# Mixture-of-experts stage: tile transposes through two PSUM banks in turn, output stored by group and by tile

**Profiler page.** The page is one execution under the profiler, slowest core; times in us unless marked ns, Lnnn a source line. Parts: engine busy times, 40 slices in busy tenths (PEclk is TensorE's granted clock), DMA queues, the critical chain, the costliest instruction groups (busy, mean ns, idle before and its releaser), DMA issues. The chain is left out here.

```text
span 1221.0 us, 18803 instructions
## 1 busy us (share of the span) xinstructions
PE 1076.0 (88%) x6180; PEld 904.8 (74%) x6180; DVE 801.5 (66%) x1816; ACT 521.1 (43%) x1190; POOL 163.9 (13%) x224
## 2 busy tenths in 40 slices
PE   4786799997999879988999977999778989989996
PEld 3664477776888758877888846888657878878886
DVE  5687889876777554457887676776545554655543
ACT  3565444433444454434655513555333423323221
POOL 2221000001111050230000021122115000000000
PEclk9887899999999989989999998999879999999998
DMA  9201010001000000000000050000011211211222
GB/s 292 63 1 37 1 11 1 1 1 69 1 0 0 1 11 1 0 1 1 2 0 0 1 220 1 1 0 1 1 62 49 66 44 53 61 47 50 61 69 70
DMA packets 30278, 41.18 MB, mean 34 GB/s; under 512 B 13520, under 2 KB 19482, under 8 KB 29319
## 3 DMA queue, kind: packets, MB, share of 16 engines
q1 hardware_dynamic: 29341, 39.63, 10.4%
q10 hardware_dynamic: 873, 0.72, 0.2%
HBM read 37.80 MB, written 2.54 MB: 33 GB/s over the span
## 5 line engine op out<-in xcount | busy, mean ns | idle before, releaser
L347 ACT COPY work<-psum 128x256 f32<-128x256 f32 (+2 forms) x256 | 105.0, 433 | 209.1 <-PE psum L336 203.0
L298 POOL TENSOR_TENSOR rstd<-ve,mhalf 128x1 f32<-128x1 f32 x128 | 80.8, 631 | 800.2 <-DVE ve L293 800.2
L336 PE MATMUL psum<-ident,work 128*128 128x128 f32 (+1 forms) x656 | 115.3, 289 | 43.0 <-DVE work L303 10.3
L336 PEld LDWEIGHTS psum<-ident,work 128*128 128x128 f32 (+1 forms) x656 | 79.1, 148 | 73.1 <-issue 14.2
L2040 DVE TENSOR_TENSOR work<-psum,work 128x512 f32<-128x512 f32 x68 | 47.0, 691 | 101.6 <-ACT work L1977 101.5
L1470 PE MATMUL psum<-early,work 128*128 128x352 f32 x256 | 84.9, 489 | 6.7 <-ACT zone L478 4.0
L1910 PE MATMUL psum<-x_hi,ew_hi 128*128 128x512 f32 (+1 forms) x272 | 88.0, 405 | 2.6 <-ACT work L1977 2.6
L1980 ACT CAST h_hi<-work 128x512 fp32r<-128x512 f32 x68 | 42.2, 620 | 110.7 <-DVE work L2045 100.3
L1910 PE MATMUL psum<-x_lo,ew_hi 128*128 128x512 f32 (+1 forms) x272 | 85.5, 396 | 0.0
L1910 PE MATMUL psum<-x_hi,ew_lo 128*128 128x512 f32 (+1 forms) x272 | 84.9, 394 | 0.0
L1920 PE MATMUL psum<-ew_hi,h_hi 128*128 128x256 f32 x272 | 76.6, 281 | 4.2 <-DVE x L2057 3.8
(11 more groups left out here) (253 smaller groups left out, 2537.8 us busy)
## 6 DMA issues: line engine op xcount, KB each, us to landing
work<-expert_shares SPq DMA_DIRECT2D x64, 256.0 KB, 3.2
early<-in_experts_in SPq DMA_DIRECT2D x1, 6528.0 KB, 18.5
x<-in_x_in SPq DMA_DIRECT2D x4, 512.0 KB, 6.7
early<-in_W_in SPq DMA_DIRECT2D x2, 1024.0 KB, 5.9
out_x<-x SPq DMA_DIRECT2D x1, 2048.0 KB, 7.5
early<-in_Wk SPq DMA_DIRECT2D x1, 1024.0 KB, 6.1
early<-in_Wq SPq DMA_DIRECT2D x1, 1024.0 KB, 8.8
zone<-in_Wv SPq DMA_DIRECT2D x1, 1024.0 KB, 14.0
```

The source lines that it names most:

```text
L298: pool.tensor_tensor(rstd[:, slot:slot + 1], ve[:, slot:slot + 1], mhalf[:, 0:1], ALU.pow).then_inc(s["rstd_ready"], 1)
L336: last = pe.transpose(dst[0:rows, at:at + n], src, ident[0:n, 0:n])
L347: act.copy(dst, src).then_inc(s["tr_copied"], 1)
```

**Starting point.**

- time, median of 3 runs: 1223.0 us (1222.43 to 1223.14)
- profiled execution: its time, its span: 1222.84 us, 1221.0 us
- mean granted TensorE clock, share of full: 0.961
- busy: TensorE / VectorE / ScalarE / GpSimd: 1076.0 (88%) / 801.5 (66%) / 521.1 (43%) / 163.9 us (13%)
- store of the output: one of 2048 KB, issue to landing: 7.5 us
- broadcast loads of the shares: 64 of 256 KB, issue to landing: 3.2 us (median)

**Task.**

```python
x = x + tanh(g_ffn[3]) * moe(layernorm(x))

def moe(x):                                     # x: 2048 rows of 256
    logits = l2norm(x) @ l2norm(gate_w).T       # 16 experts
    scores = sigmoid(logits)
    topk_scores, topk_idx = top_k(scores, 8)
    topk_w = topk_scores / sum(topk_scores)
    combine = sum(one_hot(topk_idx, 16) * topk_w[..., None], axis=1)
    g = einsum('nd,edh->neh', x, w_gate)        # hidden size 128
    u = einsum('nd,edh->neh', x, w_up)
    y = einsum('neh,ehd->ned', silu(g) * u, w_down)
    routed = einsum('ned,ne->nd', y, combine)
    shared = silu(x @ sw_gate) * (x @ sw_up) @ sw_down
    return routed + shared
```

**Change tried.** In the mixture stage the four transposes of a group go to banks 5 and 4 in turn (`xt_bank`), and one waits for the last read of PSUM but one instead of the last; the first of a group still waits for all. ScalarE's copy and VectorE's subtraction read the same bank. In the last group the final down product signals after each tile (`y_ready`), and VectorE adds two tiles after two signals and two after four; before, it began after all 12 matmuls. The single store behind the barrier goes; in its place the transfer queue stores group g - 1 (512 KB) in the middle of group g, behind the share loads of unit 8, and the last four tiles one by one (128 KB each) as each is added. The other lines of the diff rename a variable of another stage (`xt_bank` to `x2_bank`) and are left out.

```diff
@@ -275,7 +275,7 @@
                        "nmr_ready", "scaled", "y_ready", "y_read"),
                1: stage_sems("ffn1", *FRONT, "h_ready", "relu_done", "hi_done", "lo_done", "h_used", "x_hi_done", "y_ready", "y_read"),
                2: stage_sems("ffn2", *FRONT, "y_ready", "y_read"),
-               3: stage_sems("moe", *FRONT, "gu_ready", "silu_done", "h_ready", "u_read", "y_read",
+               3: stage_sems("moe", *FRONT, "gu_ready", "silu_done", "h_ready", "u_read", "y_ready", "y_read",
                        "h_done", "hi_done", "h_used", "x_hi_done", "gw_ready",
                        "n2_ready", "rn_ready", "z_ready", "sig_done", "comb_ready")}
 
...
@@ -1867,13 +1867,23 @@
             at = expert_place(e) * EW + which * KD * EH
             return part[:, at:at + D] if which == 2 else part[:, at + k * EH:at + (k + 1) * EH]
 
+        def xt_bank(j):
+
+            return bank[4 + j % 2][:, 0:D]
+
         def moe_tensor(pe):
             s, tr = f_s[3], Count()
 
             def side(g1, e):
 
                 if e in XT_AT:
-                    group_transposes(pe, s, tr, g1 * GT + e - 2, e - 2)
+                    t, j = g1 * GT + e - 2, e - 2
+                    pe.wait_ge(s["xn_ready"], t + 1)
+                    wait(pe, s["tr_copied"], tr.n - min(j, 1))
+                    for k in range(KD):
+                        last = pe.transpose(xt_bank(j)[:, k * P:(k + 1) * P], xn[j % 2][:, k * P:(k + 1) * P], ident[:])
+                    last.then_inc(s["tr_filled"], 1)
+                    tr.up()
                 if e == LG_AT:
                     pe.wait_ge(s["tr_copied"], tr.n)
                     cols = bass.ds(g1 * 512, 512)
...
@@ -1911,7 +1921,7 @@
                                          start=n == 0, stop=n == len(passes) - 1)
                 last.then_inc(s["gu_ready"], 1)
 
-            def down(g, e):
+            def down(g, e, ends=False):
                 pe.wait_ge(s["h_ready"], NU * g + e + 1)
                 if e == 0:
                     wait(pe, s["y_read"], GT * g)
...
@@ -1921,7 +1931,10 @@
                                          h[slot(e)][:, j * P:(j + 1) * P], weights(w, e, 2),
                                          start=e == 0 and j % 2 == 0 and n == 0, stop=e == NE and n == 2,
                                          skip_group_check=True)
-                last.then_inc(s["h_used"], 1)
+                    if ends:
+                        last.then_inc(s["y_ready"], 1)
+                if not ends:
+                    last.then_inc(s["h_used"], 1)
 
             def group(g, front, first=False):
 
...
@@ -1944,7 +1957,7 @@
             looped(pe, [(tr, 7)], G - 2, lambda i: group(i + 1, True))
             group(G - 1, False)
             down(G - 1, NE - 1)
-            down(G - 1, NE)
+            down(G - 1, NE, True)
             end_stage(pe, "pe")
 
         def moe_scalar(act):
...
@@ -1954,7 +1967,7 @@
                 if e in XT_AT:
                     t = g1 * GT + e - 2
                     act.wait_ge(s["tr_filled"], tr.up())
-                    act.copy(x_hi[:, :, bass.ds(t * P, P)], bank[5][:, 0:D].rearrange("p (a b) -> p a b", a=KD)
+                    act.copy(x_hi[:, :, bass.ds(t * P, P)], xt_bank(e - 2).rearrange("p (a b) -> p a b", a=KD)
                              ).then_inc(s["x_hi_done"], 1)
                 if e == LG_AT:
                     act.wait_ge(s["tr_filled"], tr.up())
...
@@ -2004,7 +2017,7 @@
                     t = g1 * GT + e - 3
                     cols = bass.ds(t * P, P)
                     dve.wait_ge(s["x_hi_done"], t + 1)
-                    dve.tensor_tensor(x_lo[:, :, cols], bank[5][:, 0:D].rearrange("p (a b) -> p a b", a=KD),
+                    dve.tensor_tensor(x_lo[:, :, cols], xt_bank(e - 3).rearrange("p (a b) -> p a b", a=KD),
                                       x_hi[:, :, cols].bitcast(F32), ALU.subtract).then_inc(s["tr_copied"], 1)
                 if e <= GT and not (isinstance(g1, int) and g1 == 0 and e < 2):
                     group_front_vector(dve, s, e, g1 * GT)
...
@@ -2050,10 +2063,13 @@
                 dve.tensor_tensor(h_lo[slot(e)][:], hf[e % 2], h_hi[slot(e)][:].bitcast(F32),
                                   ALU.subtract).then_inc(s["h_ready"], 1)
 
-            def residual(g):
-                dve.wait_ge(s["h_used"], NU * g + NU)
+            def residual(g, ends=False):
+                if not ends:
+                    dve.wait_ge(s["h_used"], NU * g + NU)
                 for j in range(GT):
                     t = g * GT + j
+                    if ends:
+                        dve.wait_ge(s["y_ready"], 4 if j // 2 else 2)
                     dve.scalar_tensor_tensor(xt(t), bank[6 + j // 2][:, (j % 2) * D:(j % 2 + 1) * D], tg[:, 7:8],
                                              xt(t), ALU.mult, ALU.add).then_inc(s["y_read"], 1)
 
...
@@ -2068,11 +2084,17 @@
             group(0, True, True)
             looped(dve, [(chain_n, 2 * GT + 2 + 6)], G - 2, lambda i: group(i + 1, True))
             group(G - 1, False)
-            residual(G - 1)
+            residual(G - 1, True)
             end_stage(dve, "dve")
 
         def moe_sync(sp):
             s = f_s[3]
+            o = out.rearrange("(t p) d -> p t d", p=P)
+            xo = x[:].rearrange("p (t d) -> p t d", t=T)
+
+            def store(t, n):
+                sp.wait_ge(s["y_read"], t + n)
+                sp.dma_start(o[:, t:t + n, :], xo[:, t:t + n, :]).then_inc(ld["out"], 16)
 
             for g in range(G):
                 sp.wait_ge(s["tr_copied"], 7 * g + 7)
...
@@ -2084,6 +2106,10 @@
                         sp.wait_ge(s["h_done"], NU * (n // NE) + n % NE + 1)
                     sp.dma_start(share[e % RING], shares[g * NE + e:g * NE + e + 1, :].to_broadcast([P, 512])
                                  ).then_inc(ld[f"share{e % RING}"], 16)
+                    if g and e == NE // 2:
+                        store((g - 1) * GT, GT)
+            for t in range(T - GT, T):
+                store(t, 1)
             end_stage(sp, "sp")
 
         def moe_pool_extra(pool):
...
@@ -2151,9 +2177,7 @@
             for _ in range(2):
                 end_stage(sp, "sp")
             moe_sync(sp)
-            sp.dma_start(out.rearrange("(t p) d -> p t d", p=P),
-                         x[:].rearrange("p (t d) -> p t d", t=T)).then_inc(ld["out"], 16)
-            sp.wait_ge(ld["out"], 16)
+            sp.wait_ge(ld["out"], 16 * (G - 1 + GT))
 
         @block.tensor
         def _(pe):
```

More of the change, by code:

```diff
@@ L1290, in flamingo @@
         PT2_BANKS = (3, 4, 3)
-        xt_bank = bank[5][:, 0:D]
+        x2_bank = bank[5][:, 0:D]
         def att2_tensor(pe):
@@ L1342, in step @@
                     for k in range(KD):
-                        last = pe.transpose(xt_bank[:, k * P:(k + 1) * P], xn[1 - p][:, k * P:(k + 1) * P],
+                        last = pe.transpose(x2_bank[:, k * P:(k + 1) * P], xn[1 - p][:, k * P:(k + 1) * P],
                                             ident[:])
@@ L1379, in step @@
                         act.wait_ge(s["x_filled"], t + 2)
-                        act.copy(xT_hi[1 - p][:], xt_bank.rearrange("p (a b) -> p a b", a=KD)
+                        act.copy(xT_hi[1 - p][:], x2_bank.rearrange("p (a b) -> p a b", a=KD)
                                  ).then_inc(s["x_hi"], 1)
@@ L1430, in step @@
                     dve.wait_ge(s["x_hi"], t + 2)
-                    dve.tensor_tensor(xT_lo[1 - p][:], xt_bank.rearrange("p (a b) -> p a b", a=KD),
+                    dve.tensor_tensor(xT_lo[1 - p][:], x2_bank.rearrange("p (a b) -> p a b", a=KD),
                                       xT_hi[1 - p][:].bitcast(F32), ALU.subtract).then_inc(s["x_lo"], 1)
```

**Forecast.** TensorE was taken to bound the mixture. Savings of 2 us ahead of the first group, 10.5 us inside the groups and 5.7 us at the end sum to about 18 us, giving 1205 us, range 1200 to 1212.

**Outcome.** The kernel now needs 1.8% less time.

The changed kernel takes 1201.5 us (median of 4 runs, 1200.66 to 1202.02); the kernel before took 1223.1 us beside it. The ratio is 0.9824, with a 95% interval of 0.9806 to 0.9841: 21.5 us faster. The profiled execution took 1202.02 us with a span of 1200.2 us, 20.8 us shorter than the span before. The mean granted clock is 0.964 (0.961 before), and the work of the engines is as it was: TensorE is busy for 1073.1 us (1076.0), VectorE for 804.3 (801.5).

A forecast was written before the change was run, and what follows sets the result against it.

The forecast's parts named there:

- the nine waits inside the groups: Mixture, units transposing a tile: waits for the single bank, 11.5 us on TensorE's own path, 10.5 us counted as saved.
- VectorE would fall behind in a few units: Mixture: VectorE, with stretched operations, may lag once the waits go, so 10.5 us of the 11.5 are counted.
- Three more such waits ahead of the first group: Before the first group: three bank waits, 3.0 us; the normalised tile is waited for next, so 2 us saved.
- 5.7 us at the end: Kernel end: additions finish about 0.8 us sooner, and only 128 KB left to store removes 4.9 us.
- The way to 1226 us: Whole kernel: fuller TensorE (half clock, five units, some 4 us each) or held-up share loads cost more; slower: chance 0.02.

**Why the change saved 21.5 us, and which step of the prediction was mis-sized.**

The main cause is that TensorE no longer waits, in nine units that transpose a tile, for VectorE to read the tile before out of the only bank. A unit that transposed took 5.6 to 6.3 us before and takes 4.38 now; after what VectorE's lag takes back, that is 12.6 us of the 20.8 by which the traced span shrank. The earlier stores and additions at the end gave 6.2 us, and the transposes ahead of the first group 1.4. With the two banks alone, without the new stores, the kernel took 1208.5 us against 1225.0 of the kernel before on the same chip, and the stretch from the first transpose to the last unit was 311.7 us long, as in the changed kernel (312.3) and not as before it (327.0). The wait came from the order of VectorE's work, and a second bank is not the only cure: with the new stores, one bank and the strict wait the kernel took 1217.4 us, and with the subtraction moved to the end of its own unit besides, eight of the nine waits vanished and it took 1203.9 us.

The prediction was 1205 us (1200 to 1212), and 1201.5 was measured. Its terms add up to 18.2 us, 2.6 less than the 20.8 of the traces: the waits gave 2.1 more and the end 0.5 more, the transposes ahead of the first group 0.6 less, and 0.7 came from a stretch for which nothing was counted. The other 0.7 us up to 21.5 is the distance between the two profiled executions and the medians. Step by step:

- *TensorE bounds the mixture, and the nine waits inside the groups lie on its path: right, but mis-sized.* I counted 10.5 us: 11.5 us of idle time less 1 us for VectorE falling behind. They gave 12.6. The idle time printed in the brackets is less than what a wait costs: it starts at the modelled end of the last matmul, which the trace shows as 0.28 us long, while matmuls of that kind start every 0.12 us. So 0.16 us of each wait hides under a matmul that is drawn longer than it holds up the next, and behind a wait the transposes themselves took 0.03 to 0.06 us longer. The periods show the whole: 5.68 us a unit in the second group (17.05 over three) against 4.39 now, 1.30 us for waits printed as 1.07 to 1.16. Over nine units the starts of the transposes moved by 13.25 us (5.46, 3.89 and 3.90 in the three groups). The subtraction of two start times of the same instruction is the surer reading, and it stood beside the brackets. The Trainium skill ("Perfetto Trace Analysis", section "Identifying the Most-Contended Engine") warns that the busy share of matmuls is a poor measure of how close a kernel is to the peak, since they are pipelined. The idle time between them misleads here as well, by 0.16 us each time.
- *VectorE would fall behind in a few units: right, 0.7 us of the 13.25.* It happened only in the first group. There GpSimd still splits weights, and VectorE's operations on SBUF are stretched:

```profile
916.40 12.54 POOL L815 TENSOR_TENSOR ew_lo<-early,ew_hi 128x768 fp32r<-128x768 f32 x6
...
917.85 1.02 DVE L2058 TENSOR_TENSOR work<-work 128x512 f32<-128x512 f32 x1
918.80 0.41 DVE L2020 TENSOR_TENSOR x_lo<-psum,x_hi 128x256 fp32r<-128x256 f32 x1
919.13 1.61 DVE L303 TENSOR_SCALAR work<-x,mv,rstd 128x256 f32<-128x256 f32 x1
920.67 2.33 DVE L2063 TENSOR_TENSOR h_lo<-work,h_hi 128x512 fp32r<-128x512 f32 x1
```

  The first row is GpSimd's, from 916.40 to 928.94; the others are from a unit in which VectorE works without a pause. All are from the changed kernel. h_lo takes 2.33 us instead of 0.69, the normalisation 1.61 instead of 0.40, and x_lo, which reads PSUM, keeps its 0.41. A unit of VectorE's work is then longer than TensorE's 4.38 us (5.8 us from one first product to the next, then 6.6). TensorE, no longer held back by the bank, ran into VectorE at the end of these units: a wait for h_lo of 0.32 us appeared, and from the last transposes to the router product it took 9.25 us instead of 8.56. In the second and third group nothing was given back.
- *Three more such waits ahead of the first group, counted as 2 us: somewhat high, 1.39.* The wait for the bank went, and the normalised tile was what came next, as I had said; its waits were 0.47, 0.99 and 0.16 us. The next 0.66 us, up to the first group, can't be credited to the change: in the kernel with the new stores and one bank, which keeps the old waits and has the same instructions there, that stretch took 22.27 us against 23.55 before, 1.3 us less, by when the granted clock rose from its half level (1.2 GHz) to the full one (2.4 GHz).
- *5.7 us at the end, 0.8 by earlier additions and 4.9 by a small last store: right in both parts, 6.2 measured.* The additions end 0.7 us sooner (0.8 expected), since they begin after half of the last down product. Of the closing 7.9 us of barrier and store 2.45 are left (3 expected), so 5.5 came from the store. With the new stores alone, on one bank, the stretch from the last unit's first product to the end was 7.3 us, as in the changed kernel, against 13.5 before. With the last four tiles in one transfer instead of four the tail was 8.3 us, so the split gives 1.0; the other 4.5 come from storing three quarters early. The barrier cost next to nothing: behind the last addition the store was issued after 0.07 us with it and after 0.02 without.
- *The way to 1226 us, stores that hold up the share loads or a slower clock: neither came.* With the new stores alone the trace shows no wait of TensorE for the loads, VectorE's one wait for a load was 2.5 us (2.6 before), and the granted clock from 940 to 1180 us of the span was 1.00 before and after.

**What to carry to other kernels.**

When a bounding engine waits for a buffer, look at where its last reader stands in its own engine's order. If that reader stands behind work that depends on the waiting engine's next step, the wait comes back in every unit; a second buffer removes it, and so does moving the reader forward into idle time, which costs no memory and here gave nearly the same. Size such a wait by the distance between starts of the same instruction in a unit with it and a unit without it, not by the idle time printed.

A store at the end costs a fixed part and a part that grows with its size. Store what is finished while the bounding engine works: that gave 4.5 us here. Splitting the last piece gave 1.0, for a landing that is 1.1 us shorter; four issues of 0.45 us each fall a little behind four additions of 0.4.

**What the runs showed of the hardware.**

- Stores from the queue, with no loads beside them, landed in 1.8 us (128 KB, four in a row), 2.9 us (512 KB) and 7.5 us (2048 KB). From the last two it is 4.6 us for 1536 KB, 0.30 us for 100 KB; then 1.4 us are fixed, and 128 KB should take 1.8 us, as it did. Issuing one took the queue 0.39 to 0.45 us. The Trainium skill ("DMA: Bandwidth & Descriptors", section "Anatomy of one DMA — SWDGE (gpsimd) path") gives 2.0 us and the bytes over 436 GB/s for transfers that GpSimd issues. Estimated by that, 2048 KB would take 6.8 us and 128 KB 2.3; these transfers of the sync queue have a smaller fixed part (1.4 us) and a lower rate (1536 KB in 4.6 us are 342 GB/s).
- 512 KB stored between the share loads took 4.3 us against 2.9 alone, and no engine waited longer for a load.
- Several of VectorE's operations on SBUF were stretched while GpSimd ran its own: h_lo 3.4 times (0.69 to 2.33 us), the normalisation 4.0 times (0.40 to 1.61), one of four columns ten times (0.17 to 1.75). Those that read PSUM kept their 0.41 and 0.68 us. The Trainium skill ("SBUF — State Buffer", section "Who interferes with whom") says that a VectorE instruction with two SBUF inputs contends with a GpSimd instruction that reads SBUF, since its second input comes through a shared read interface. For h_lo (two SBUF inputs) and x_lo (one from PSUM) the trace agrees. Two tensors in SBUF aren't the only case, though: the normalisation reads one tensor and two scalars for each partition and was stretched as much. The reason wasn't tested.
